# A selective-scan block with experts on eight cores: wider B and C products on GpSimd, and the wide exponential one unit ahead

## The edit

The B product of a state covers all four channel tiles in one 1024-wide instruction, so DB has eight buffers and the product is issued at the third unit of the state before. The C product covers two channel tiles (512 wide) and waits for the second of their scans; the sums on TensorE and on VectorE are 512 wide as well. All C products go to GpSimd: the 15 of the second chunk that VectorE had are moved. The wide exponential of the first chunk is issued one unit earlier, ahead of the decay exponential and the diagonal tiles. The first B product waits for all four tiles of DU.

```diff
--- before.py
+++ after.py
@@ -32,9 +32,11 @@
 MOD_SLOTS = 4
 MOD_ROWS, MOD_COLS = MOD_ORDER[:2], MOD_ORDER[2:]
 
-NBC, NEA, NDB, NH, NHC, NG, NP, NDI = 4, 4, 4, 3, 8, 4, 4, 3
+NBC, NEA, NDB, NH, NHC, NG, NP, NDI = 4, 4, 8, 3, 8, 4, 4, 3
 LOADS = 8
 SUM_LAG = 4
+EA_LEAD = 1
+DB_STEP = 2
 WARM = 30
 
 
@@ -54,7 +56,7 @@
 
 def hc_on_pool(q, i):
 
-    return i not in VECTOR_C[q]
+    return i // 2 not in VECTOR_C[q]
 
 
 def sum_on_vector(q, n):
@@ -70,7 +72,7 @@
 AFTER = ((1.0, 6.0, 6.5, 10.0, 12.0, 3.0), (4.0, 9.5, 10.5, 10.5, 16.0, 4.5))
 SCALED_FROM = (27.5, 22.0)
 KEEP = ((0.0, 2), (0.5, 2), (1.5, 2), (3.0, 1), (3.0, 4), (8.0, 3), (8.5, 2), (9.5, 2), (11.0, 3), (11.5, 2), (12.0, 1), (12.0, 3), (13.0, 1), (14.0, 1), (14.5, 3))
-VECTOR_C = ((), (12, 13, 19, 20, 22, 23, 27, 29, 30, 34, 43, 51, 55, 59, 61))
+VECTOR_C = ((), ())
 VECTOR_SUMS = ((3,), (4, 9, 15))
 LAST = 90
 
@@ -165,12 +167,16 @@
             if i == 0:
                 if q:
                     tasks += [("bc", q, n) for n in range(NBC)]
-                tasks += [unit_task(q, "db", 0), unit_task(q, "db", 1)]
+                tasks += [unit_task(q, "db", 0)]
                 if q == 0:
                     tasks += [("diag", 0)] + [("pdb", j) for j in range(PDB_LEAD)]
             elif i % DT == DT - 1 and i // DT + NBC < NS:
                 tasks += [("bc", q, i // DT + NBC)]
-            if i < UNITS and (q == 0 or not in_psum(q, i)):
+            if q == 0 and i == 0:
+                tasks += [("ea", q, k) for k in range(EA_LEAD)]
+            if q == 0 and i + EA_LEAD < UNITS:
+                tasks += [("ea", q, i + EA_LEAD)]
+            elif q and i < UNITS and not in_psum(q, i):
                 tasks += [("ea", q, i)]
             if i < UNITS and in_psum(q, i):
                 tasks += [("em", q, i)]
@@ -182,13 +188,13 @@
                 tasks += [("red", i)]
             if 1 <= i <= UNITS:
                 tasks += [("scan", q, i - 1)]
-            if i + 2 < UNITS:
-                tasks += [unit_task(q, "db", i + 2)]
-            if 2 <= i < UNITS + 2:
-                tasks += [unit_task(q, "hc", i - 2)]
+            if i % DT == DB_STEP and i + DT - DB_STEP < UNITS:
+                tasks += [unit_task(q, "db", i + DT - DB_STEP)]
+            if i % 2 == 1 and 2 < i < UNITS + 2:
+                tasks += [unit_task(q, "hc", i - 3)]
             if q + 1 < NQ and i >= SUM_LAG and (i - SUM_LAG) % DT == DT - 1:
                 tasks += [("hl", q, (i - SUM_LAG) // DT)]
-            if i >= SUM_LAG:
+            if i >= SUM_LAG and i % 2 == 0:
                 tasks += [("accv" if sum_on_vector(q, (i - SUM_LAG) // DT) else "acc", q, i - SUM_LAG)]
             at += [(i, task) for task in tasks]
         return at
@@ -349,11 +355,16 @@
 
         def db_done(eng, q, i):
             kind = "dbp" if dbu_on_pool(q, i) else "dbv"
-            eng.wait_ge(S[kind], nth[kind, q, i])
+            eng.wait_ge(S[kind], nth[kind, q, i - i % DT])
 
         def hc_done(eng, q, i):
             kind = "hcp" if hc_on_pool(q, i) else "hcv"
-            eng.wait_ge(S[kind], nth[kind, q, i])
+            eng.wait_ge(S[kind], nth[kind, q, i - i % 2])
+
+        def pair(buf, slots, q, i):
+
+            at = (q * UNITS + i) % slots
+            return buf[:, at:at + 2]
 
         def before(q, i, k):
 
@@ -362,7 +373,7 @@
 
         def db_free(eng, q, i):
 
-            old = before(q, i, NDB)
+            old = before(q, i + DT - 1, NDB)
             if old:
                 eng.wait_ge(S["scan"], nth["scan", *old])
 
@@ -379,12 +390,14 @@
         def times_b(eng, q, i, sem):
 
             n, dt = divmod(i, DT)
-            if i < 2 * DT and q == 0:
-                eng.wait_ge(S[f"dum{dt % 2}"], dt // 2 + 1)
+            if i == 0 and q == 0:
+                for k in range(2):
+                    eng.wait_ge(S[f"dum{k}"], 2)
             db_free(eng, q, i)
             eng.wait_ge(*bc_load(q, n))
-            eng.tensor_tensor(DB[:, (q * UNITS + i) % NDB], DU[:, dt, main_of(q)], bc_slot(q, n)[:, 0:CH],
-                              ALU.mult).then_inc(sem, 1)
+            at = (q * UNITS + i) % NDB
+            eng.tensor_tensor(DB[:, at:at + DT], DU[:, :, main_of(q)],
+                              bc_slot(q, n)[:, 0:CH].unsqueeze(1).to_broadcast([128, DT, CH]), ALU.mult).then_inc(sem, 1)
 
         def times_c(eng, q, i, sem):
 
@@ -393,9 +406,9 @@
             if old:
                 kind = "accv" if sum_on_vector(old[0], old[1] // DT) else "acc"
                 eng.wait_ge(S[kind], nth[kind, *old])
-            eng.wait_ge(S["scan"], nth["scan", q, i])
-            eng.tensor_tensor(HC[:, (q * UNITS + i) % NHC], H[:, (q * NS + n) % NH, dt], c_part(q, n),
-                              ALU.mult).then_inc(sem, 1)
+            eng.wait_ge(S["scan"], nth["scan", q, i + 1])
+            eng.tensor_tensor(pair(HC, NHC, q, i), H[:, (q * NS + n) % NH, dt:dt + 2],
+                              c_part(q, n).unsqueeze(1).to_broadcast([128, 2, CH]), ALU.mult).then_inc(sem, 1)
 
         def dt_on_pool(dt):
             return dt % 2 == 1
@@ -497,8 +510,8 @@
                     at = q * NS + n - NBC
                     if at >= 0:
 
-                        for dt in range(DT):
-                            db_done(eng, at // NS, at % NS * DT + dt)
+                        db_done(eng, at // NS, at % NS * DT)
+                        for dt in range(0, DT, 2):
                             hc_done(eng, at // NS, at % NS * DT + dt)
                     eng.dma_start(bc_slot(q, n), bcs[n:n + 1, 2 * q * CH:2 * q * CH + 2 * CH].to_broadcast(
                         [128, 2 * CH])).then_inc(bc_load(q, n)[0], 16)
@@ -890,7 +903,7 @@
                     old = q * NS + n - NH
                     if dt == 0 and old >= 0:
 
-                        for r in range(DT):
+                        for r in range(0, DT, 2):
                             hc_done(eng, old // NS, old % NS * DT + r)
                         if old < NS * (NQ - 1):
                             eng.wait_ge(S["hl"], old + 1)
@@ -901,14 +914,14 @@
                     q, i = k
                     n, dt = divmod(i, DT)
                     hc_done(eng, q, i)
-                    part = HC[:, (q * UNITS + i) % NHC]
+                    part, sums = pair(HC, NHC, q, i), YA[:, dt:dt + 2]
                     if n == min(n for n in range(NS) if sum_on_vector(q, n)):
                         if q:
                             eng.wait_ge(S["x1"], q)
-                        eng.tensor_copy(YA[:, dt], part).then_inc(S["accv"], 1)
+                        eng.tensor_copy(sums, part).then_inc(S["accv"], 1)
                     else:
-                        eng.wait_ge(S["accv"], nth[task] - DT)
-                        eng.tensor_tensor(YA[:, dt], YA[:, dt], part, ALU.add).then_inc(S["accv"], 1)
+                        eng.wait_ge(S["accv"], nth[task] - DT // 2)
+                        eng.tensor_tensor(sums, sums, part, ALU.add).then_inc(S["accv"], 1)
                 elif what == "x1":
 
                     q, = k
@@ -1139,8 +1152,8 @@
                             eng.wait_ge(S["mx"], 2 * DT)
                     hc_done(eng, q, i)
                     last = max(n for n in range(NS) if not sum_on_vector(q, n))
-                    eng.matmul(bank_y(dt), ID[:], HC[:, (q * UNITS + i) % NHC], start=n == 0 and dt % 2 == 0,
-                               stop=n == last and dt % 2 == 1).then_inc(S["acc"], 1)
+                    eng.matmul(banks[dt // 2][:], ID[:], pair(HC, NHC, q, i).rearrange("p k t -> p (k t)"), start=n == 0,
+                               stop=n == last).then_inc(S["acc"], 1)
                 elif what == "mean":
                     q, = k
                     eng.wait_ge(S["c_avg"], 1)
```

## What the kernel has to compute

```python
h = layernorm(x) * (1 + ca) + sa
u = causal_conv4(h) + conv_b
dt, B, C = split(u @ xproj_w.T)              # 128, 16 and 16 wide
delta = softplus(dt @ dtproj_w + dtproj_b)
A = -exp(A_log)                              # (512 channels, 16 states)
# for each token t, channel d, state n:
state[d, n] = exp(delta[t, d] * A[d, n]) * state[d, n] + delta[t, d] * B[t, n] * u[t, d]
y[t, d] = sum_n state[d, n] * C[t, n]  + u[t, d] * D_skip[d]
x = x + ga * y
h = layernorm(x) * (1 + cb) + sb
x = x + gb * top2_of_8_experts(h)            # silu, hidden width 2048 in all
```

## The kernel as it stood

| us from start | length | TensorE | VectorE | ScalarE | GpSimd | granted clock |
|---|---|---|---|---|---|---|
| 84 to 104 (first chunk) | 20.0 | 20.00 | 16.30 | 17.85 | 17.39 | 1.00 |
| 104 to 134 | 30.0 | 29.48 | 25.38 | 26.14 | 25.83 | 1.00 |
| 134 to 153.5 | 19.5 | 16.99 | 17.00 | 15.63 | 15.32 | 0.91 |
| 153.5 to 181 | 27.5 | 23.41 | 23.53 | 21.76 | 23.84 | 1.00 |
| 181 to 200 (second chunk) | 19.0 | 15.59 | 15.19 | 5.78 | 17.13 | 0.91 |
| 200 to 230 | 30.0 | 28.88 | 27.74 | 16.51 | 25.47 | 0.83 |
| 230 to 272 | 42.0 | 42.00 | 31.68 | 17.36 | 36.68 | 1.00 |
| 272 to 293 | 21.0 | 21.00 | 13.24 | 4.25 | 4.26 | 1.00 |
| 293 to 309 | 16.0 | 15.39 | 7.85 | 5.28 | 0.00 | 0.95 |
| 309 to 362 | 53.0 | 48.71 | 12.09 | 5.03 | 0.00 | 0.98 |

### One profiled run, no edit

The page is one execution under the profiler, slowest core; times in us unless marked ns, Lnnn a source line. Parts: engine busy times, 40 slices in busy tenths (PEclk is TensorE's granted clock), DMA queues, the critical chain, the costliest instruction groups (busy, mean ns, idle before and its releaser), DMA issues.

```text
span 361.9 us, 5868 instructions; the slowest of 8 cores (359.2 to 361.9 us)
## 1 busy us (share of the span) xinstructions
PE 328.1 (91%) x1744; PEld 275.7 (76%) x1744; DVE 247.0 (68%) x532; ACT 184.5 (51%) x388; POOL 194.1 (54%) x274
## 2 busy tenths in 40 slices
PE   8358989699999997988869999999999999999995
PEld 8248434699998996976559775888888877888884
DVE  3768638958797879887987799965889316221131
ACT  1268068878889887888624646423541124100010
POOL 5450000398898896998879978994994000000000
PEclk9765799569999999899989995899999999899999
DMA  6999200511255542787211211110200001000001
GB/s 157 316 326 273 80 0 1 106 19 32 94 166 147 134 136 38 156 182 237 60 29 33 58 52 37 58 51 9 60 0 1 2 1 61 0 0 2 0 0 58
DMA packets 18783, 28.66 MB, mean 79 GB/s; under 512 B 2544, under 2 KB 8240, under 8 KB 18752
## 3 DMA queue, kind: packets, MB, share of 16 engines
q1 hardware_dynamic: 18752, 28.29, 28.9%
HBM read 27.17 MB, written 1.11 MB: 78 GB/s over the span
## 4 chain that ended last, share of the span: by engine, by line
PE 69%; DVE 14%; issue 6%; ACT 6%; DMA 3%; DVEq 0%; POOL 0%; SPq 0%; ACTq 0%; POOLq 0%
PE pb L1233 16%; PE pb L1223 14%; PE pb L1117 12%; PE pb L1142 10%; PE pb L1035 4%; DVE H L897 3%; DMA XT<-in_x 3%; DVE EA L872 2%; PE pb L1054 2%; PE pb L1075 2%; ACT DIAG L625 2%; PE pb L1062 2%; PE pb L1211 1%; PE pb L1151 1%; PE pb L1175 1%
## 5 line engine op out<-in xcount | busy, mean ns | idle before, releaser
L386 POOL TENSOR_TENSOR DB<-DU,BC 128x256 f32<-128x256 f32 x128 | 95.9, 754 | 25.3 <-DVE H L897 24.2
L683 ACT ACTIVATE pb<-RD,AN 128x256 f32<-128x256 f32 x125 | 59.1, 476 | 53.0 <-DVE H L897 51.8
L397 POOL TENSOR_TENSOR HC<-H,BC 128x256 f32<-128x256 f32 x113 | 84.7, 751 | 1.5 <-DVE H L897 1.0
L1117 PE MATMUL pb<-DIAG,DUT 128*128 128x128 f32 x512 | 72.5, 290 | 8.9 <-DVE EA L872 3.6
L1117 PEld LDWEIGHTS pb<-DIAG,DUT 128*128 128x128 f32 x512 | 68.2, 202 | 15.0 <-issue 9.1
L1142 PE MATMUL pb<-HC,ID 128*128 128x256 f32 x224 | 67.1, 400 | 2.1 <-POOL HC L397 1.6
L1233 PE MATMUL pb<-G,WD 128*128 128x256 f32 x256 | 60.1, 387 | 0.0
L1223 PE MATMUL pb<-H,WM 128*128 128x256 f32 x256 | 59.7, 382 | 0.0
L872 DVE SCALAR_TENSOR_TENSOR EA<-EA,pb 128x512 f32<-128x512 f32 x64 | 43.3, 677 | 18.0 <-ACT EA L666 13.6
L1233 PEld LDWEIGHTS pb<-G,WD 128*128 128x128 f32 x256 | 49.5, 194 | 7.1 <-issue 0.2
L1223 PEld LDWEIGHTS pb<-H,WM 128*128 128x128 f32 x256 | 48.6, 191 | 7.2 <-issue 0.4
(11 more groups left out here) (140 smaller groups left out, 333.2 us busy)
## 6 DMA issues: line engine op xcount, KB each, us to landing
BC<-bcs SPq DMA_DIRECT2D x32, 256.0 KB, 3.9
WM<-in_wmod SPq DMA_DIRECT2D x8, 512.0 KB, 12.1
WD<-in_wdT SPq DMA_DIRECT2D x8, 512.0 KB, 5.8
WM<-in_wupT SPq DMA_DIRECT2D x8, 512.0 KB, 8.7
WM<-in_wmodA SPq DMA_DIRECT2D x4, 512.0 KB, 12.4
XT<-in_x SPq DMA_DIRECT2D x2, 512.0 KB, 6.2
XT<-in_x SPq DMA_DIRECT2D x1, 1024.0 KB, 9.8
XR<-in_xT SPq DMA_DIRECT2D x1, 1024.0 KB, 10.1
```

Source lines behind the costliest of these rows:

```text
L386: eng.tensor_tensor(DB[:, (q * UNITS + i) % NDB], DU[:, dt, main_of(q)], bc_slot(q, n)[:, 0:CH], ALU.mult).then_inc(sem, 1)
L397: eng.tensor_tensor(HC[:, (q * UNITS + i) % NHC], H[:, (q * NS + n) % NH, dt], c_part(q, n), ALU.mult).then_inc(sem, 1)
L683: eng.activation(main_decay(q, i), RD[:, dt, PRE + q * CH:PRE + q * CH + CH], ACT.Exp, scale=AN[:, dt, n:n + 1]).then_inc(S["em"], 1)
L1117: t = eng.matmul(banks[2 + i % PDB_BANKS][:, j * 128:j * 128 + 128], DUT[:, dt, j * 128:j * 128 + 128], DIAG[:, n % NDI, j], start=True, s ...
```

## Timing with the edit

New time over old: 1.0134, so slower.

The changed kernel takes 369.22 us (median of 4 executions, 369.05 to 370.7) where the kernel before takes 364.75 us in the same comparison: 4.5 us more, a ratio of 1.0134 with a 95% interval of 1.0105 to 1.0163. The profiled execution took 369.05 us; its spans lie between 363.8 and 367.3 us by core, against 359.2 to 361.9 us before.

A forecast was written before the change was run, and what follows sets the result against it. The prediction took TensorE to bound 84 to about 134 us, VectorE and ScalarE 134 to 181; it summed 364.8 - 5 (lead) - 2 (C products) plus about 0.5 (later C pairs) to a stated 357.5 us, between 352 and 364.5.

The forecast's parts named there:

- the one on GpSimd: GpSimd, B products and C pairs: wider instructions take less time in sum, four units falling from 6.0 to 4.9 us.
- The lead of the wide exponential: First chunk, 134 to 181 us: one unit of lead removes most VectorE waits for that exponential, worth about 5 us.
- only the waits of the last seven states or so lie where VectorE sets the end: First chunk: only about seven states' waits count, each gaining 0.7 us, about 5 us in all.
- TensorE had shown as full there: First chunk, 84 to about 134 us: TensorE is full and keeps its columns, so little is won.
- GpSimd's instructions: GpSimd: a 1024-wide B product takes 2.3 us in place of 3.0, a C pair 1.27 in place of 1.50.
- 0.5 us on the chunk's end for later C pairs: End of the chunk: C pairs come later and add about 0.5 us.
- The C products of the second chunk: Second chunk, 200 to 230 us: about ten of 15 C products leave busy VectorE there, winning 2 us.
- The way to the other side: Where TensorE is full: late C pairs stop its queue perhaps 0.5 us in 16 states, near 368 us; slower had chance 0.17.

## Looking back

### Why the prediction was wrong

Forecast were 357.5 us, faster; measured were 369.2 us against 364.8. The main cause is the 1024-wide B product: with B products one by one again, and all else of the change kept, the kernel took 362.7 us, so the product costs 6.5 us. 5.3 of them lie in the first chunk: 4.1 come back when the product is cut into four instructions, as VectorE operations had lasted until the product's end, and 1.2 are a later start of the chunk's first scan. The step that failed is the one on GpSimd: the prediction counted the wide instructions only as a shorter sum (6.0 us of GpSimd's time for four units falling to 4.9) and put at nothing what one long instruction does to VectorE and what it means that all four parts come at once.

The work on the C products is a second cost, 5.6 us: the lead of the wide exponential alone gave 357.1 us, and the lead with C pairs, wide sums and all C products on GpSimd gave 362.7. From one kernel to the next this is 364.8 - 7.7 (lead) + 5.6 (C) + 6.5 (B) = 369.2; these are differences of successive kernels, so they add up of themselves, and in another order the sizes can differ. The size of the B term has a second witness: the wide product alone, put into the kernel before, made it 372.6 us, 7.7 us slower.

The forecast's own sum does not come out either: 364.8 - 5 - 2 + 0.5 is 358.3, not 357.5. Against a miss of 11.7 us this is small.

- **The lead of the wide exponential, forecast at 5 us.** The mechanism was right and the term too small: alone it gave 7.7 us, 7.0 of them in the first chunk, and VectorE's 13 waits for that exponential (13.6 us) fell to one (2.3 us). What failed here is "only the waits of the last seven states or so lie where VectorE sets the end". The chunk's first half gained as well, though TensorE had shown as full there: on the median of the cores the 32nd of the 64 scans ended at 124.1 us instead of 126.5. Full by the busy share did not mean that TensorE set the end all the time.
- **GpSimd's instructions, forecast at 2.3 us for a wide B product and 1.27 us for a C pair.** Measured were 2.385 and 1.314 us. The sizes were right. What failed was taking a shorter sum on GpSimd as all that the width changes.
- **What was left out: VectorE stands behind GpSimd's instruction.** When VectorE reached an update of the residual with two operands in SBUF, or certain copies and small operations from SBUF to SBUF, while a B product ran, the operation lasted until that had ended. A four-column operation on the gate took 2.20 us, 0.65 before, and ended with the product; the four updates of the residual took 1.79 us each instead of 0.73, and 31 of 32 on the eight cores ended 0.54 or 0.55 us after a product. With the product cut into four instructions at the same place, under the same signal, the gate operation took 0.58 us, the updates 0.95 us, and the first chunk ended 4.1 us sooner, though that kernel as a whole took 370.8 us, as the first scan of its second chunk waited still longer, 4.23 us. The lead alone ended the first chunk at 172.4 us; in the changed kernel it ended at 179.5, where it had ended at 179.4, so the lead's gain was given back within that chunk.
- **What was left out: the whole group has to be there.** The first scan of the second chunk needs one quarter of its B product and waits for all of it, behind the last C pair: 3.81 us in place of 1.68, of which 1.6 go when the B products are taken one by one (2.18 us). The first scan of the first chunk starts at 78.0 us with the wide product and at 76.8 with products one by one. The forecast put 0.5 us on the chunk's end for later C pairs, and nothing on its beginning.
- **The C products of the second chunk, forecast to win 2 us by leaving VectorE.** No run shows this gain. Between 200 and 230 us, where it was counted, TensorE had been busy 28.88 of 30.00 us in the kernel before, so its gaps there came to 1.1 us. Moved alone, in the kernel before, the products made it 371.3 us, 6.6 us slower: scans waited for GpSimd's B products 14 times, 8.2 us in all. From 230 to 272 us GpSimd had been busy 36.68 of 42.00 us, nearer its limit than VectorE at 31.68. In pairs, and with B products one by one, the move costs less than this, if anything: with 8 of the 32 pairs back on VectorE the kernel took 362.5 us, and 362.7 without.
- **The way to the other side, a C pair queued behind a B product, near 368 us.** That the time came close is mostly luck. TensorE's waits for C pairs in the first chunk came to 2.5 us over three waits, not 0.5 us in each of 16 states. From 176 to 290 us they come to 6.3 us, 1.6 in the kernel before; but they are 6.3 us with B products one by one too, so there it is the C part and not the wide product ahead of it that makes them.

What stays open: how the 5.6 us of the C part divide between pairing and the move, as pairs without the move were not tried in the kernel before; and how much of the second chunk's loss is TensorE's clock. With the B product cut into four, cores with 23.9 to 27.3 us at the lower level (1.2 GHz) after the first chunk took 4 to 5 us longer there than cores with 13.7 us, but with B products one by one, cores with 10.2 us took 1.0 to 1.6 us longer than cores with 13.7.

### What to carry to other kernels

Fewer and wider instructions on GpSimd shortened its own sum here (76.2 us for the B products instead of 95.9), but the length of each was also the time for which VectorE could be stopped (2.20 us behind a product of 2.35) and the time until the first of its parts could be used. Before widening one, list the VectorE instructions with two SBUF operands that run beside it: their lengths in the trace show the cost already (here, in the kernel before, 1163 ns for a scan with its decay in SBUF against 736 with it in PSUM). A change of three parts is best taken apart: here one part alone was worth 7.7 us and the other two hid it.

### What was not expected of the hardware

An operation of VectorE on 128x4 values took 2.20 us while a GpSimd instruction of 2.35 us was running, and 0.17 us when it came again just after; a copy of 128x512 took 2.52 us beside such an instruction, where another took 0.40. VectorE is shown as busy meanwhile, so its waits do not tell of it, and its busy share stayed at 68%; the spread of one operation's lengths does tell. GpSimd's lengths spread as well: a C pair that began while an update of the residual on VectorE was still unfinished took 1.72 us instead of 1.27.
